# Softmax row sums from ScalarE's accumulator instead of a VectorE reduction

**Profile.** The page is one execution under the profiler, slowest core; times in us unless marked ns, Lnnn a source line. Parts: engine busy times, 40 slices in busy tenths (PEclk is TensorE's granted clock), DMA queues, the critical chain, the costliest instruction groups (busy, mean ns, idle before and its releaser), DMA issues.

```text
span 2179.5 us, 31709 instructions
## 1 busy us (share of the span) xinstructions
PE 2059.2 (94%) x9656; PEld 1676.2 (77%) x9656; DVE 1549.2 (71%) x2294; ACT 1224.8 (56%) x2567; POOL 815.2 (37%) x633
## 2 busy tenths in 40 slices
PE   6779999999999999788999999999999999999999
PEld 6567887888888887566777777777777777777777
DVE  3478888888888886795676667667666666666665
ACT  3266666676666664453555554564555455455453
POOL 1023332333333333453434434443443443444342
PEclk9889999999999999898999999999999999999999
DMA  9712333222332213421011001101101100110100
GB/s 215 167 39 59 102 95 85 77 76 73 100 93 80 83 50 128 150 88 40 1 39 39 6 34 39 39 0 39 39 0 39 39 15 24 39 39 0 39 20 20
DMA packets 148023, 127.87 MB, mean 59 GB/s; under 512 B 88720, under 2 KB 99216, under 8 KB 147936
## 3 DMA queue, kind: packets, MB, share of 16 engines
q1 hardware_dynamic: 147936, 126.89, 19.8%
HBM read 83.21 MB, written 43.65 MB: 58 GB/s over the span
## 4 chain that ended last, share of the span: by engine, by line
PE 36%; issue 9%; POOL 7%; DVE 5%; ACT 1%; DVEq 0%; POOLq 0%; ACTq 0%
PE acc L1533 22%; PE g_bank L1515 7%; PE g_bank L1519 7%; POOL a L1302 3%; DVE y L1430 3%; POOL hT L1295 2%; POOL x L1288 2%; ACT y L1364 1%; PE g_bank L1493 1%; DVE x L1447 1%; DVE w_f L1090 1%; POOL rstds L1110 0%; DVE y L1436 0%; DVE lo_peak L1101 0%; DVE stats L1068 0%
## 5 line engine op out<-in xcount | busy, mean ns | idle before, releaser
L1430 DVE SCALAR_TENSOR_TENSOR y<-g_bank,s_col,y 128x512 f32<-128x512 f32 x768 | 573.9, 747 | 415.3 <-ACT y L1364 381.6
L1533 PE MATMUL acc<-w,a 128*128 128x512 f32 x3072 | 762.2, 397 | 0.2 <-POOL a L1302 0.2
L1533 PEld LDWEIGHTS acc<-w,a 128*128 128x128 f32 x3072 | 576.2, 189 | 138.3 <-POOL a L1302 2.6
L1302 POOL TENSOR_TENSOR a<-y,a 128x512 fp32r<-128x512 f32 x256 | 331.5, 1295 | 613.4 <-ACT a L1377 612.7
L1515 PE MATMUL g_bank<-hT,w 128*128 128x512 f32 x1024 | 415.2, 405 | 31.2 <-DVE y L1430 15.5
L1519 PE MATMUL g_bank<-hT,w 128*128 128x512 f32 x1024 | 404.0, 394 | 0.0
L1364 ACT ACTIVATE y<-g_bank,b_col,s_col 128x512 f32<-128x512 f32 x256 | 199.1, 778 | 322.4 <-PE g_bank L1519 206.1
L1377 ACT ACTIVATE a<-y 128x512 fp32r<-128x512 f32 x256 | 162.2, 634 | 261.7 <-DVE y L1436 261.7
L583 POOL TENSOR_TENSOR prob<-prob,inv 128x1232 f32<-128x1232 f32 x64 | 144.1, 2251 | 432.4 <-DVE inv L765 432.4
L645 ACT ACTIVATE prob<-prob,neg_peak 128x77 f32<-128x77 f32 x1024 | 274.9, 356 | 2.2 <-DVE neg_peak L757 2.2
L1515 PEld LDWEIGHTS g_bank<-hT,w 128*128 128x128 f32 x1024 | 193.6, 189 | 93.8 <-DVE y L1430 26.2
(11 more groups left out here) (90 smaller groups left out, 2210.9 us busy)
## 6 DMA issues: line engine op xcount, KB each, us to landing
x_sb<-in_x SPq DMA_DIRECT2D x16, 1024.0 KB, 6.0
res<-in_x SPq DMA_DIRECT2D x64, 256.0 KB, 3.1
x_kept_dram<-res SPq DMA_DIRECT2D x64, 256.0 KB, 2.0
x<-x_kept_dram SPq DMA_DIRECT2D x16, 1024.0 KB, 5.3
out_x<-x SPq DMA_DIRECT2D x64, 256.0 KB, 2.0
w_codes<-in_fc_q SPq DMA_DIRECT2D x32, 256.0 KB, 3.0
k_kept_dram<-k_out SPq DMA_DIRECT2D x32, 154.0 KB, 6.1
k_diag<-k_kept_dram SPq DMA_DIRECT2D x64, 77.0 KB, 3.5
```

The lines of the kernel that those rows point to most:

```text
L1302: nc.gpsimd.tensor_tensor(a[:, f % 2, LO, :], y[:, f % 2, :], a[:, f % 2, HI, :].bitcast(F32), ALU.subtract).then_inc(a_lo, 1)
L1430: nc.vector.scalar_tensor_tensor(out=y[:, f % 2, :], in0=g_bank[k][:, :], scalar=s1_col[:, k, f:f + 1], in1=y[:, f % 2, :], op0=ALU.mult, ...
L1533: mm = nc.tensor.matmul(acc[:, t, :], a[:, f % 2, s, t * P:(t + 1) * P], w[f][:, W2 + m, :], start=(f == 0 and i == 0), stop=(f == NF - 1 ...
```

**Starting point.**

| | before |
|---|---|
| median of 3 executions | 2173.52 us (2173.38 to 2175.91) |
| profiled execution, span | 2179.5 us |
| TensorE matmul busy | 2059.2 us (94%) |
| VectorE busy | 1549.2 us (71%) |
| ScalarE busy | 1224.8 us (56%) |
| GpSimd busy | 815.2 us (37%) |
| line 645, the exponentials, 1024 times | 274.9 us |

**Task.**

```python
def _L0_xattn_ref(query, key_in, value, mask, w_q, ...):
    q = _split_heads(query @ w_q.T + b_q)
    k = _split_heads(key_in @ w_k.T + b_k)
    v = _split_heads(value @ w_v.T + b_v)
    scores = jnp.einsum('bhqd,bhkd->bhqk', q, k) / jnp.sqrt(jnp.float32(D_K))
    scores = jnp.where(mask == 0, jnp.float32(-1000000000.0), scores)
    attn = jax.nn.softmax(scores, axis=-1)
    out = jnp.einsum('bhqk,bhkd->bhqd', attn, v)
    out = out.transpose(0, 2, 1, 3).reshape(query.shape[0], -1, D_MODEL)
    return out @ w_out.T + b_out
...
x = x + _L0_xattn_ref(_layernorm(x, axis=-1), ctx_1024, ctx_1024, mask, ...)
x = x + _L0_ffn_ref(_layernorm(x, axis=-1), ...)
```

**Patch.** The exponentials are given an accumulator output, which adds the results of each row into `total`. The reduction over the probabilities on VectorE, its semaphore and the wait on it are gone; the reciprocal now waits for the exponentials alone.

```diff
-        exp_done, totalled, inverted, normed = (sem(n) for n in ("exp_done", "totalled", "inverted", "normed"))
+        exp_done, inverted, normed = (sem(n) for n in ("exp_done", "inverted", "normed"))
...
                         ins = nc.scalar.activation(tile, tile, ACT.Exp, scale=1.0,
-                                                   bias=neg_peak[:, g, t * HG + j:t * HG + j + 1])
+                                                   bias=neg_peak[:, g, t * HG + j:t * HG + j + 1],
+                                                   accum_out=total[:, g, t * HG + j:t * HG + j + 1])
                     if t == TT - 1:
                         ins.then_inc(exp_done, 1)
...
                 if exists(b):
                     dve.wait_ge(exp_done, b * KT + (g + 1))
-                    nc.vector.tensor_reduce(total[:, g, :], by_head(g), AX.X, ALU.add).then_inc(totalled, 1)
-                    dve.wait_ge(totalled, b * KT + (g + 1))
                     nc.vector.reciprocal(inv[:, g, :], total[:, g, :]).then_inc(inverted, 1)
```

**Effect.** New time over old: 1.0058, so slower.

The changed kernel is slower by 0.6%: 2189.15 us (2186.74 to 2190.24) against 2174.72 us (2173.38 to 2178.51) for the kernel before on the same chip, a ratio of 1.0058 with a 95% interval of 1.0044 to 1.0073. The profiled execution has a span of 2187.1 us.

The account below looks back on a forecast made before the run. The prediction took TensorE to set the pace in the attention, busy 231.47 of 240 us. An overrun of ScalarE of 36 us, less some 10 us from the freer VectorE, gave 2200 us, slower by 1.2%; range 2155 to 2270 us.

Parts of the forecast that it names:

- cost term: On ScalarE in the attention: loaded groups overrun 11.76 us by 2.2 us per sequence, 36 us over 16 sequences.
- TensorE sets the pace: In the attention: TensorE is busy 231.47 of 240 us, so at most about 8.5 us, near 3.6%, can be won.
- The price of a sum on ScalarE: On ScalarE, 16 times per group: each accumulator output adds 0.22 us, 3.5 us per group.
- the lower bound of the forecast: On ScalarE: 0.09 us per sum, if the accumulator only ends the overlap of the exponentials.
- The two groups in four that carry normalisations or evictions of the transposed input: On ScalarE: with the price these groups take 13.3 and 12.5 us, over 11.76 us by 2.2 us per sequence.
- Little of VectorE's sum lies on the path: On VectorE: about 92 us of sums go, but TensorE's transposes waited only 9.2 us in 400 us for VectorE.
- the freer VectorE gives back some 10 us: On VectorE: without the sum, some 10 us come back, set against the 36 us of overrun.
- The other side: Price near 0.09 us: ScalarE fits in every group, VectorE's shorter queue shortens TensorE's waits, about 2160 us; faster had chance 0.25.

**Why the forecast had the direction and missed the size.**

The main cause of the slowdown is that ScalarE's loop, with 128 accumulator reads more in each pass, no longer jumps back at once. At each of its five jumps ScalarE now stands still for 3.9 to 5.4 us, 25.0 us in all, until its next instruction is there. TensorE waits behind it, and the five sequences with a jump become 32.7 us longer. With ScalarE's loop written out the changed kernel took 2161.45 us, 0.8% under the kernel before beside it, and with the kernel before merely lengthened in this loop, by waits on semaphores that had long been reached, the five stops came too and it took 1.6% more. That the stops load instructions is read from the queue that carries them: in the loop it moved no packet in the kernel before, and in the changed kernel one in each of the five stops, behind whose end ScalarE's next instruction starts within 1.5 us. Whether the loop's length or its place in the program decides was not told apart. The Trainium skill, page "Runtime: NRT & Kernel Launch", section "Instruction fetch mechanics", says that a taken branch whose target is outside the two pages held at the time has to wait until the page is fetched by DMA. The trace agrees with the fetch and the wait, with 5.42 us at one jump; how many pages are held and how many instructions a page has no run here shows.

What failed in the forecast is its cost term: 36 us for an overrun of ScalarE, built on a price of 0.22 us per sum, where the price measured 0.09 us and nothing overran. The measured loss comes from the jump, which the forecast put at nothing. The steps one by one:

- **TensorE sets the pace, and about 3.6% of the attention can be won.** Right. In the changed kernel without the jump TensorE was busy 239.07 of 240 us, and a sequence took 45.4 us in place of 46.9 us.
- **The price of a sum on ScalarE, taken as 0.22 us.** Wrong by more than a factor of two. An instruction of its own does read each accumulator out, 199 ns long, which the forecast priced near 0.26 us, but it overlaps with the exponential before it and with the one behind it: exponentials in a row now start every 0.34 us (median), against 0.25 us before (eight in 2.10 us, the last of them 0.356 us long). The price is 0.09 us, at most 1.5 us for a group of 16, the lower bound of the forecast. ScalarE's busy time rose by 88.7 us over 1,024 sums, 0.087 us each.
- **The two groups in four that carry normalisations or evictions of the transposed input overrun TensorE's pace, by 2.2 us per sequence, 36 us in all.** This term did not come about. With 1.5 us more, the group with the normalisations comes by the forecast's own sum to some 11.3 us, under the 11.76 us of a group. With its loop written out the changed kernel made TensorE wait less, not more: it waited 5.2 us for VectorE from 160 to 800 us, against 25.3 us before.
- **Little of VectorE's sum lies on the path; the freer VectorE gives back some 10 us.** This was mis-sized. With ScalarE's loop written out, the reads on ScalarE and the sum kept, the kernel took 2206.17 us; without the sum 2161.45 us. There the removal is worth 45 us, the reads alone cost 31 us (from 2174.71 us), and the two together are a gain of 13 us. That 31 us lies near the forecast's 36 us is luck: as far as they were traced (some 20 us) they arise in VectorE's queue and not by an overrun of ScalarE. The forecast looked only at TensorE's waits in the kernel before; but low parts that TensorE waits for stand behind the sum in VectorE's queue, and the reads delay the sum.
- **The other side: a price near 0.09 us, which ScalarE has room for, and about 2160 us.** This describes the change without the jump well: 2161.45 us.
- **The jump.** The forecast has no term for it. The changed kernel stands at 1.0058 of the kernel before, and at 0.992 with ScalarE's loop written out; these 1.4%, 30 us, turn the gain into the measured loss of 14 us (written out, the kernel before gained 0.2% as well, so some 1.2% belong to the stops). So the direction came out right for a reason that was not in the sum.

**What to carry to other kernels.**

Count the instructions that a change adds to a loop, also those that stand in no line of the source, such as one read per accumulator; a loop that jumps back freely may stop at every jump when it grows, as here with 128 more in a pass (where the limit lies no run here shows). In the profile it shows as idle time "issue" ahead of the first instruction of the body, as many times as there are jumps, with packets of the instruction queue inside the idle time; writing the loop out on that one engine tests it, and here it was also the cure. And value work on an engine that is not the bottleneck by what stands behind it in its queue, not by its share of busy time.

**What was not expected of the hardware.**

- A stop of 5 us on ScalarE costs TensorE more than 5 us. In the stretch behind the wait shown the mean granted clock was 0.55, so most of it ran at the lower of its two levels (1.2 of 2.4 GHz), after TensorE had stood still for 4.86 us. The two stretches, the stop and what follows, in the changed kernel by the columns of the table of stretches (length, busy time of TensorE, its weight loads, VectorE, ScalarE and GpSimd, granted clock, DMA share, GB/s):

```profile
401.00:406.40 5.40, 1.87 (x14) 1.62 (x12) 0.66 (x1) 0.05 (x1) 1.28 (x1) 1.00 0.98 341
406.40:414.00 7.60, 6.27 (x18) 5.11 (x19) 4.67 (x5) 5.64 (x28) 0.00 (x0) 0.55 0.17 26
```

  The sequence with this stop was 7.7 us longer than one without. In the 7 to 8 us behind the five stops the clock was 0.76, 0.55, 0.78, 0.54 and 0.78: behind the two lowest the sequence lost 2.2 and 2.3 us more than the stop itself, behind the others 0.9 to 1.1 us.
- During that stop the DMA engines were busy 0.98 of the time. Over the five stops of 4.9, 5.4, 3.9, 5.4 and 5.4 us that share was 0.84, 0.98, 0.85, 0.99 and 0.99. What differs between the stops is the time before the instruction packet starts, 2.2 us in the shortest and 3.6 to 3.7 us in the three longest. Whether the other loads hold the packet up was not tried.
- 128 more instructions per pass that wait for something long fulfilled took no time that shows, as long as ScalarE's instructions were there: a sequence without a jump took 46.9 us in the lengthened kernel too.
